# A row sum for the first unit, other steps for the late stages, and a bias by matmul in a four-layer kernel

### What does this kernel compute?

```python
x = x + L0(x)        # shared and chosen experts, relu
x = x + L1(x)        # 8 experts and a shared one, silu(x @ Wg) * (x @ Wu) @ Wd
# L2
h = relu(einsum('bsh,bha->bsa', x, W1[language]) + b1[language])
a = x + einsum('bsa,bah->bsh', h, W2[language]) + b2[language]
normed = (a - mean(a)) * rsqrt(var(a) + 1e-5)
x = x + normed * gamma[language] + beta[language]
# L3
x = x + einsum('bnh,boh->bno', x, W3[subject]) + bias[subject]
```

### Which lines change?

Unit 0 joins units 1 and 2 in taking the mean from a row sum over the two halves of x, made by GpSimd and split by ScalarE and GpSimd; the semaphore counts shift by one. Most stages of unit 2 come one step earlier, as do norm, add and the rest of unit 3 (from steps 43 to 50 to steps 39 to 48), and the base of unit 4. The bias of unit 4 is added by two matmuls of one row into `part_ps`, and what then remains of the base, a copy to the output stage, is done by ScalarE where VectorE did an addition.

```diff
--- before.py
+++ after.py
@@ -53,12 +53,11 @@
 WHEN = [dict(zip(STAGES, at)) for at in (
     (9, 10, 11, 11, 12, 12, 12, 13, 13, 13, 13, 14, 14, 14, 15, 15, 16, 16, 17, 18),
     (17, 18, 19, 19, 20, 20, 20, 21, 21, 21, 21, 22, 22, 22, 23, 23, 24, 25, 25, 26),
-    (25, 26, 27, 28, 29, 29, 29, 30, 31, 31, 32, 33, 33, 34, 34, 34, 36, 36, 36, 37),
-    (34, 34, 35, 35, 36, 36, 36, 37, 37, 37, 38, 39, 43, 43, 45, 45, 46, 48, 46, 50))]
-for u in (0, 3):
-    del WHEN[u]["xs"]
+    (25, 26, 26, 27, 28, 28, 28, 29, 30, 30, 31, 32, 32, 33, 33, 34, 35, 35, 36, 36),
+    (34, 34, 35, 35, 36, 36, 36, 37, 37, 37, 38, 39, 39, 40, 40, 43, 46, 48, 46, 48))]
+del WHEN[3]["xs"]
 WHEN += [{"x2": 42, "up": 43, "hid": 44, "down": 45, "res": 46, "square": 46, "split": 47, "var": 47, "eps": 49,
-          "scaled": 48, "base": 51, "final": 52, "beta": 41}]
+          "scaled": 48, "base": 48, "final": 50, "beta": 41}]
 STAGES += ["split", "beta", "scaled", "base", "final"]
 
 
@@ -695,7 +694,7 @@
 
                 b0, nb, t0, c0, n = unit(i)
                 out = unit_ps[i][:, m, c0:c0 + n]
-                if "xs" in WHEN[i]:
+                if i < SUMMED:
                     for part in range(2):
                         pe.matmul(out, minus_mean[:], xsr[i // 2][:, part, 0:n], start=part == 0, stop=False, skip_group_check=True)
                     return
@@ -709,8 +708,8 @@
                 b0, nb, t0, c0, n = unit(i)
                 if i == 0:
                     pe.wait_ge(b2_done, 1)
-                if "xs" in WHEN[i]:
-                    pe.wait_ge(xs_lo, i)
+                if i < SUMMED:
+                    pe.wait_ge(xs_lo, i + 1)
                 mean_part(i, 1)
                 if i == END:
                     x_part(i, 0)
@@ -774,12 +773,14 @@
                 for dt in range(DT):
                     pe.wait_ge(beta_hi, dt + 1)
                     pe.wait_ge(beta_lo, dt + 1)
+                pe.wait_ge(small_full, 16 * late_small)
                 for q in range(2):
                     out = part_ps[:, q]
+                    pe.matmul(out, ones[0:1, :], biasb[0:1, END_B, :], start=True, stop=False, skip_group_check=True)
                     for dt in range(DT):
                         c = slice(dt * D, (dt + 1) * D)
                         bh, bl = xh[:, dt, beta_at], xl[:, dt, beta_at]
-                        pe.matmul(out, bh, w3[END_B][:, 0, c], start=dt == 0, stop=False, skip_group_check=True)
+                        pe.matmul(out, bh, w3[END_B][:, 0, c], start=False, stop=False, skip_group_check=True)
                         pe.matmul(out, bh, w3[END_B][:, 1, c], start=False, stop=False, skip_group_check=True)
                         pe.matmul(out, bl, w3[END_B][:, 0, c], start=False, stop=False, skip_group_check=True)
 
@@ -1149,11 +1150,19 @@
 
             def row_sum_hi(i):
 
-                act.wait_ge(xs_sum, i)
-                act.wait_ge(l2_down, i)
+                act.wait_ge(xs_sum, i + 1)
+                if i:
+                    act.wait_ge(l2_down, i)
                 if i == 2:
                     act.wait_ge(stored[0], 32)
                 A(xsr[i // 2][:, 0], xst[:], ACT.Copy).then_inc(xs_hi, 1)
+
+            def base_stage(i):
+
+                b0, nb, t0, c0, n = unit(i)
+                act.wait_ge(part_done, 2)
+                act.wait_ge(stored[i % 2], 32 * (i // 2))
+                A(ostage[:, i % 2, c0 // P:c0 // P + 2], part_ps, ACT.Copy).then_inc(base_done, 1)
 
             def diag_stage(i):
 
@@ -1184,7 +1193,7 @@
 
             hooks = placed({"x2": lambda i: both_hi(x2_done, x2_hi, i), "x3": lambda i: both_hi(x3_done, x3_hi, i),
                             "xs": row_sum_hi, "scale": scale_stage, "split": split_hi_part, "hid": hid_hi_stage,
-                            "diag": diag_stage})
+                            "diag": diag_stage, "base": base_stage})
             for b in range(B):
                 hooks.setdefault(late_step(b), []).insert(0, lambda b=b: late_hi(b))
             hooks.setdefault(24, []).append(beta_hi_part)
@@ -1368,12 +1377,12 @@
 
                 b0, nb, t0, c0, n = unit(i)
                 pool.wait_ge(x2_done, DT * (i + 1))
-                if i > 1:
-                    pool.wait_ge(xs_lo, i - 1)
+                if i:
+                    pool.wait_ge(xs_lo, i)
                 else:
                     pool.wait_ge(w_lo, PLAIN0 + L1_CH * NE1 + B)
                 G(xst[:], x[:, 0, t0:t0 + n], x[:, 1, t0:t0 + n], ALU.add).then_inc(xs_sum, 1)
-                pool.wait_ge(xs_hi, i)
+                pool.wait_ge(xs_hi, i + 1)
                 lo_part(xsr[i // 2][:, 1], xst[:], xsr[i // 2][:, 0]).then_inc(xs_lo, 1)
 
             def square_lo_stage(i):
@@ -1858,22 +1867,13 @@
                     V.scalar_tensor_tensor(xl[:, dt, split_at], y[:, dt, c0:c0 + n], cols[:, b0, 2 + dt:3 + dt],
                                            xh[:, dt, split_at].bitcast(f32), ALU.mult, ALU.subtract).then_inc(split_lo, 1)
 
-            def base_stage(i):
-
-                b0, nb, t0, c0, n = unit(i)
-                dve.wait_ge(stored[i % 2], 32 * (i // 2))
-                dve.wait_ge(small_full, 16 * late_small)
-                for part in range(2):
-                    dve.wait_ge(part_done, part + 1)
-                    V.tensor_tensor(ostage[:, i % 2, c0 // P + part], part_ps[:, part], biasb[:, b0], ALU.add).then_inc(base_done, 1)
-
             def final_stage(i):
 
                 b0, nb, t0, c0, n = unit(i)
+                dve.wait_ge(base_done, 1)
                 dve.wait_ge(rstd_done, i + 1)
                 for part in range(2):
                     q = c0 // P + part
-                    dve.wait_ge(base_done, part + 1)
                     dve.wait_ge(scaled_done, part + 1)
                     V.scalar_tensor_tensor(ostage[:, i % 2, q], scaled_ps[:, part], rstd[:, q:q + 1],
                                            ostage[:, i % 2, q], ALU.mult, ALU.add).then_inc(out_ready, 1)
@@ -1895,7 +1895,7 @@
                             "hid": hid_stage, "res": res_stage, "square": square_stage, "eps": eps_stage,
                             "norm": norm_stage, "add": add_stage,
                             "outa": lambda i: out_stage(i, 0), "outb": lambda i: out_stage(i, 1),
-                            "split": split_lo_part, "base": base_stage, "final": final_stage})
+                            "split": split_lo_part, "final": final_stage})
             for b in range(B):
                 hooks.setdefault(late_step(b) - 1, []).append(lambda b=b: center_w2(b))
             hooks.setdefault(24, []).append(beta_lo_part)
```

### What does the profiler show before the change?

How to read it: one execution, slowest core, us unless ns; L and a number is a source line. 1 busy time by engine, 2 the same in 40 slices (tenths; PEclk the granted TensorE clock), 3 DMA queues, 4 the chain that set the end, 5 groups by cost and what they waited for, 6 DMA issues and landing times.

```text
span 1602.4 us, 22577 instructions
## 1 busy us (share of the span) xinstructions
PE 1592.0 (99%) x7986; PEld 1354.9 (85%) x7986; DVE 1096.3 (68%) x1661; ACT 864.8 (54%) x1563; POOL 510.3 (32%) x452
## 2 busy tenths in 40 slices
PE   9999999999999999999999999999999999999998
PEld 8898898898897888888888888888888888888888
DVE  6665565466679777777777777776776776656555
ACT  5543343343565665665565565565565565555343
POOL 2121121124745431431431431431431441146110
PEclk9999999999999999999999999999999999999999
DMA  6522131131321010010010010010010000021000
GB/s 226 183 92 68 53 106 52 52 105 53 105 80 40 14 40 27 14 40 27 14 40 27 14 39 27 17 37 27 21 33 27 25 29 27 27 65 44 13 14 27
DMA packets 28763, 79.05 MB, mean 49 GB/s; under 512 B 4838, under 2 KB 9830, under 8 KB 28534
## 3 DMA queue, kind: packets, MB, share of 16 engines
q1 hardware_dynamic: 28070, 76.39, 14.8%
q0 software_dynamic: 304, 1.10, 0.2%
q10 hardware_dynamic: 288, 0.26, 0.1%
HBM read 75.64 MB, written 2.10 MB: 49 GB/s over the span
## 4 chain that ended last, share of the span: by engine, by line
PE 98%; DVE 1%; DMA 0%; issue 0%; ACT 0%; SPq 0%; DVEq 0%
PE sum L424 13%; PE sum L425 13%; PE sum L426 13%; PE up L556 13%; PE up L558 13%; PE up L557 13%; PE up L424 7%; PE up L425 6%; PE up L426 6%; DMA raw<-in_shared 0%; PE sum L738 0%; PE sum L513 0%; PE sum L704 0%; PE sum L764 0%; PE sum L763 0%
## 5 line engine op out<-in xcount | busy, mean ns | idle before, releaser
L1028 ACT ACTIVATE hidden_hi<-up_tile 128x512 fp32r<-128x512 f32 x256 | 161.2, 630 | 187.3 <-DVE up_tile L1663 163.3
L907 ACT ACTIVATE hidden<-up 128x256 fp32r<-128x256 f32 (+1 forms) x224 | 106.3, 475 | 247.0 <-PE sum L426 203.7
L1658 DVE TENSOR_TENSOR gate_tile<-up,gate_tile 128x512 f32<-128x512 f32 x192 | 130.0, 687 | 142.3 <-PE up L558 142.3
L1668 DVE TENSOR_TENSOR hidden_lo<-up_tile,hidden_hi 128x512 fp32r<-128x512 f32 x256 | 196.0, 785 | 44.0 <-ACT hidden_hi L1028 44.0
L1599 DVE SCALAR_TENSOR_TENSOR hidden<-up,hidden 128x256 fp32r<-128x256 f32 (+1 forms) x224 | 120.3, 537 | 154.4 <-ACT hidden L907 153.1
L556 PE MATMUL up<-x_sums,gate_up 128*128 128x512 f32 x512 | 199.5, 390 | 0.0
L426 PE MATMUL sum<-hidden_hi,down 128*128 128x512 f32 x512 | 199.4, 390 | 0.0
L424 PE MATMUL sum<-hidden_hi,down 128*128 128x512 f32 x512 | 199.4, 390 | 0.0
L425 PE MATMUL sum<-hidden_lo,down 128*128 128x512 f32 x512 | 199.4, 389 | 0.0
L558 PE MATMUL up<-x_sums,gate_up 128*128 128x512 f32 x512 | 199.4, 389 | 0.0
L557 PE MATMUL up<-x_sums,gate_up 128*128 128x512 f32 x512 | 199.4, 389 | 0.0
(11 more groups left out here) (267 smaller groups left out, 3700.6 us busy)
## 6 DMA issues: line engine op xcount, KB each, us to landing
raw<-in_experts SPq DMA_DIRECT2D x64, 512.0 KB, 3.6
raw<-in_l SPq DMA_DIRECT2D x54, 512.0 KB, 3.5
raw<-in_shared SPq DMA_DIRECT2D x11, 512.0 KB, 5.0
raw<-in_w SPq DMA_DIRECT2D x8, 256.0 KB, 2.5
raw<-in_xT SPq DMA_DIRECT2D x3, 512.0 KB, 5.7
out<-out_stage SPq DMA_DIRECT2D x6, 256.0 KB, 2.1
gate_w<-in_gw POOLq DMA_DIRECT2D x1, 1024.0 KB, 7.8
raw<-in_w SPq DMA_DIRECT2D x16, 64.0 KB, 2.4
```

Source lines behind the costliest of these rows:

```text
L1028: A(hi[:, i], cu[:, i], ACT.Copy).then_inc(hi_done, 1)
L1658: V.tensor_tensor(t, ps, t, ALU.add).then_inc(c_done[m], 1)
L1668: V.tensor_tensor(lo[:, i], cu[:, i], hi[:, i].bitcast(f32), ALU.subtract).then_inc(lo_done, 1)
```

### How long did it take before?

| | before |
|---|---|
| median of 3 runs | 1604.2 us (1604.12 to 1605.66) |
| profiled execution | 1604.2 us, its span 1602.4 us |
| granted TensorE clock | 0.999 |
| TensorE matmul busy | 1592.0 us (99%) |
| VectorE busy | 1096.3 us (68%) |
| ScalarE busy | 864.8 us (54%) |
| GpSimd busy | 510.3 us (32%) |
| chain that ended last | TensorE 98%, VectorE 1% |

### What happened to the run time?

New time over old: 1.0079, so slower.

The kernel after takes 1617.41 us (median, 1616.24 to 1618.56), the kernel before 1604.6 us in the same comparison: a ratio of 1.0079, with a 95% interval of 1.0061 to 1.0096. It is slower by 12.8 us where 8.5 us were forecast, and lies 0.9 us above the range.

What follows compares the result with a forecast made beforehand. The prediction took TensorE to bound the changed stretch, so holds on its queue add straight to the time. Its terms, 3.5 + 2.2 + 2.0 + 0.8 + 0.6 - 0.1, gave +9.0 us, taken as 8.5: 1612.7 us, between 1608.0 and 1616.5.

Steps and rivals of the forecast that it cites:

- Step 1: Unit 0: TensorE's product from the hidden activations starts late, waiting for the row sum through ScalarE; +3.5 us, saved matmuls inside the wait.
- Step 2: Unit 2's up product, moved a step ahead, still starts at 1544.88, waiting for the output add to free its bank; +2.2 us.
- Step 3: Unit 2's down product stands in the step of its own hidden activations, with too little work between; +2.0 us.
- Step 4: Unit 3: the 2.39 us wait for VectorE stays, while the moved matmuls leave TensorE's queue shorter; about +0.8 us.
- Step 5: The end: unit 3's norm and add delay the last take by some 0.6 us; the base on ScalarE gives back 0.1 us.
- The other way: Earlier steps remove TensorE's waits of 2.4 and 1.5 us and the row sum spares 0.9 us: 1599.4 us; faster given 0.05.

### Why the time went up by more than was forecast

The main cause is the row sum for unit 0. Put alone on the kernel before it costs 6.7 us of the 12.8 us (1611.14 us), and taken alone out of the kernel after it gives 5.9 us back (1611.53 us). It spares TensorE four 512-wide matmuls, 0.9 us, but needs GpSimd, ScalarE and GpSimd again, one behind the other, at a moment when GpSimd is still splitting the last late weight. ScalarE waits 3.95 us for it in its own order of instructions, so the tile of that step, the hidden activations and the product made from them on TensorE all come late. TensorE waits 2.9 us, is granted half its clock, waits 0.8 us more, and has its full clock back only ten microseconds after the first wait.

**Step 1, the cost of that wait: the mechanism and the 3.5 us were right, the cost of the stretch was not.** The forecast followed the queues of GpSimd and ScalarE and put the wait at 3.5 us, and nothing on top of it. With 18 spare matmuls in the waits of the kernel with this part alone, so that TensorE was hardly idle, the granted clock stayed at 1.00 and the variance of unit 0 came 3.5 us late, which is that number. Without them it was 6.7 us late. The missing term is the clock: 3.2 us, because the engine that had waited is granted 0.50 of its clock afterwards. The forecast had no term for it at all, and this is the step that failed. The Trainium skill, "TensorE: Matmul & The Clock Gate", Part 1, describes a clock gate with two levels that follows how busy TensorE has been; the run with spare matmuls agrees with it, since TensorE's being busy in the waits was all that it changed. The same page and part of the Trainium skill has back-to-back matmuls 426.7 ns apart at half clock and 512 columns; with that figure the trace agrees, with 0.43 us there against 0.23 us at full clock.

**Step 2, the up product of unit 2 a step earlier: right wait, clock again left out.** The forecast gave +2.2 us, since the product can't start before VectorE has emptied the bank by the output add. The wait grew from 1.53 to 3.69 us, by just that; with this product alone a step earlier it started at 1544.85 us, where it had started at 1544.88. But the 1.53 us wait had left the clock at 1.00, and behind 3.69 us it was 0.57 over four microseconds. Moving this one product alone cost 3.3 us (1607.72 us). That idle time lowered the clock here too is taken over from unit 0, where it was tried; this wait was not filled in any run.

**Step 3, 2 us of waiting ahead of unit 2's down product: wrong.** The forecast had this product in the same step as its hidden activations, but the change moves these from step 28 to 27 as well. There was no wait: the product followed its mean matmuls at once (1560.27 and 1561.28). This was a misreading of the table of steps, not of the trace. By chance its 2.0 us covered up for the clock that step 2 had left out.

**Step 4, unit 3: the path was right, its 0.8 us were too small.** The earlier steps were to leave the wait for VectorE where it is, at +0.8 us. It grew from 2.39 to 2.97 us, and 1.3 us were lost here in the whole change, 1.0 us with all steps of unit 2 moved and nothing else. VectorE has the same work between the take of job 3 and `x_lo`: from the start of the one to TensorE's going on behind the other it is 8.0 us before and 7.9 us after. But the take itself came 1.3 us later, counted from step 30, since the two products with the inverse root of unit 2 now stand ahead of the matmuls that it waits for. The earlier steps of unit 3 had no run of their own. The kernel before already ran at 0.58 of its clock behind this wait; that row was in the trace and would have given the missing term.

**Step 5, the end: about the right size, another cause.** The forecast blamed norm and add of unit 3, which now precede VectorE's last take, for 0.6 us, and let the bias matmuls pass for free. The take came 13.4 us late (1589.98 to 1603.41) where everything had been 13.2 us late already, so its own delay was only 0.2 us. It was TensorE's queue that lost 1.2 us: each one-row bias matmul holds it 0.63 us, with 0.3 us of idle time to take them. With the bias matmuls and the ScalarE base alone, at the old steps, the same 1.2 us appear in the trace; the time, 1605.91 us against 1604.39, is too near to the old one to prove it by itself. From there to the end of the span both kernels gain 0.1 us, which is what the forecast had for the copy on ScalarE.

**The total.** The forecast's terms were 3.5 + 2.2 + 2.0 + 0.8 + 0.6 - 0.1, 9.0 us, taken as 8.5 without a reason; the traces have 7.2 for unit 0, 3.8 for unit 2, 1.3 for unit 3 and 1.2 for the end, 13.5 us, less 0.2 us in the rest. Unit 0 has 7.2 us here and 6.7 us alone: the product from the hidden activations comes equally late in both, and the difference lies in the matmuls behind it, at the lower clock. Without its clock term the sum missed some 4.5 us (3.2 at unit 0, and 1.1 to 1.6 at unit 2), and the misread 2.0 us made up for part of that by luck. The other way that the forecast had named, a faster kernel because the earlier steps do away with both old waits and the spared 0.9 us counts, didn't come about: both waits grew.

### What carries over to other kernels?

On a kernel whose TensorE is hardly ever idle, a new wait can cost twice: its length, and the matmuls behind it at half clock. Here waits of 2.39 us and more did, and one of 1.53 us didn't; the kernel's own trace shows the clock behind the waits that it already has. Work that is moved off the bound engine is only a gain if the engines that take it over can start it in time; follow their queues, in order, to the moment when they are free. Where a wait can't be avoided, useful or even spare matmuls in it can pay: 18 of them bought back 2 to 3 us here.

### What did the runs show of the hardware?

- Waits of TensorE of 2.39, 2.91, 2.97 and 3.69 us were followed by the granted clock of 0.50; the wait of 1.53 us was not.
- The stretch at half clock had different lengths: most of four microseconds behind the waits in units 2 and 3, ten behind unit 0, where a second wait of 0.7 to 0.8 us came after only two row-sum products. Why it was longer there wasn't tried.
- With 18 spare matmuls in the two waits of unit 0 the granted clock stayed at 1.00, and the kernel was 2.1 us faster by the medians (1611.14 to 1609.06 us).
- A matmul (two instructions in the trace) with one row of weights and 256 columns in plain float32 held TensorE's queue for 0.63 us, at full clock, where a full 128-row matmul of the same width on split parts takes 0.12 us from start to start.
